# Expert stages from plain fp32 products instead of three fp32r passes of halves, with one half's second products behind the next half's first

## The chip, the cores and the metric

The kernel runs on one core of a Trainium2 chip. The metric is the device time of one launch in microseconds (us), the median of three timed runs. A profile of one further execution is at hand: for each engine it tells what ran when, and what it waited for.

## The reference

The program is a two-layer decoder on `x` of shape (2, 512, 128), in fp32, with a context of 154 rows. Only two of its six parts matter here, the two expert stages. Both start from a layer norm `h` of the residual `x`.

```python
# first expert stage, 8 experts, F = 512
h1 = relu(einsum('bth,ehf->betf', x, W1) + b1)
y  = einsum('betf,efh->beth', h1, W2) + b2
out = einsum('bte,beth->bth', gate, y)        # gate: softmax, kept while the sorted sum is below 0.8
# second expert stage, 8 experts and one shared, HALF = 192, top 2 of 8
for e in range(8):
    y = silu(xf @ wg[e].T) * (xf @ wu[e].T) @ w_down[e].T
    out = out + comb[:, e:e + 1] * y
shared = silu(xf @ sg_gate.T) * (xf @ sg_up.T) @ sg_down.T
```

Ahead of the first stage stands a linear attention and then a decoder of four layers (self attention, cross attention, feed-forward). Between the two stages stand a decayed attention and an attention with 16 heads.

## The kernel before

The tokens are two halves `b` of 512 each (one per batch row). The program is written engine by engine, with semaphores between the engines, and no scheduler moves anything: what stands first in an engine's block runs first. The eight PSUM banks are lent out by hand: `free(i)` waits until the last reader of bank `i` has read it, and `lend` names that reader.

**First products.** At the head of each expert stage `inputs()` turns the normed tokens by eight TensorE transposes into banks 6 and 7 (L1552). ScalarE copies them to `hT`, 128 features by 1024 tokens. In the kernel before it copies each bank twice (`halved_inputs`): first to `hTh` as fp32r (L1320), then to `hT` as fp32 (L1306). GpSimd then makes `hTl = hT - hTh` (`low_inputs`, L785). The weights of each expert get the same treatment: ScalarE rounds them to `wh` (L1329), GpSimd subtracts to `wl` (L779). `by_parts` then makes each first product from three matmuls that add up in one bank: `wh` by `hTh` (L1792), `wh` by `hTl` (L1793), `wl` by `hTh` (L1794). All of these sit in the tile `KHL`. In the first stage an expert has four such products for a half, of 128 rows and 512 columns, into banks 2 to 5 (`expert_up`); in the second stage also four, of 96 rows and 512 columns: two gates into banks 0 and 2, two ups into banks 1 and 3 or 4 and 5 (`glu_up`).

**Second products.** In the first stage ScalarE applies bias and relu (L1435, `probs`), and `expert_down` multiplies: for a half 16 plain fp32 matmuls of 128 by 128 by 128 into bank 6 or 7 (L1861). In the second stage ScalarE applies silu (L1515), VectorE multiplies gate and up (`glu_products`, L1238), and `glu_down` makes eight plain fp32 matmuls for a half (L2081). VectorE adds each half's result, times the gate, to `x` (`gated`, L1121, four instructions).

**Order on TensorE.** For each expert: first products of half 0, of half 1, second products of half 0, of half 1. With expert 0, the router's two plain fp32 products of 8 rows (L1836) stand behind the first products of half 0, and 8 small transposes of the logits (L1844) behind those of half 1. VectorE then works out the gates: `route0` in the first stage; in the second stage `route1`, which has the two `glu_products` of expert 0 among its steps, so that the second products of expert 0 wait for it.

**Loads.** SyncE's queue loads the weights of expert `e` when the second products of expert `e - 2` are done (`moe_down_full`, `glu_down_full`). One semaphore covers all that an expert needs.

```python
def by_parts(o, k, cols_, b):
    w = slice(b * S, (b + 1) * S)
    mm(o, wh[k][:, cols_], hTh[:, w], start=True, stop=False)
    mm(o, wh[k][:, cols_], hTl[:, w], start=False, stop=False)
    return mm(o, wl[k][:, cols_], hTh[:, w], start=False, stop=True)
```

Other places of the program already have plain fp32 products with 512 columns: the router (L1836) and the projections of the decayed attention (L1908, L1912, `w1a` by `hT`).

Of the kernel before, what the change touches and what calls it, by code (L numbers as in the profile page):

```python
# [13 lines left out]
P = 128  # L14
# [12 lines left out]
E = 8  # L27
# [140 lines left out]


def inputs_before():  # L170

    layers = B + sum(p.what == "turn" for step in ORDER.steps for p in step.pieces)
    return dict(moe=layers, glu=layers + 3 * B)


INPUTS = inputs_before()


# [29 lines left out]
def decoder(nc, a, out):  # L208
    ctx = ExitStack()
    with ctx:  # L210
# [143 lines left out]
        hTh, hTl = KHL[:, 0, :], KHL[:, 1, :]  # L354
        wh = [KHL[:, 2, k * FF:(k + 1) * FF] for k in range(2)] + [KHL[:, 4, 0:FF]]
        wl = [KHL[:, 3, k * FF:(k + 1) * FF] for k in range(2)] + [KHL[:, 4, FF:2 * FF]]

# [6 lines left out]
        class q:  # L364
# [18 lines left out]
            w_expert1 = sem("w_expert1")  # L383
            w_l1 = sem("w_l1")
# [65 lines left out]
            split_high = sem("split_high")  # L450
            split_ready = sem("split_ready")
# [55 lines left out]
        def _(sp):  # L507
# [31 lines left out]
            def load_expert0(k, e):  # L539
                w = (q.w_expert0, q.w_expert1)[k]  # L540
                sp.dma_start(ew1[k][:, :], a["W1"][e]).then_inc(w, 16)
                sp.dma_start(ew2[k][:, :].rearrange("p (c n) -> p c n", c=F0CH),
                             a["W2"][e].rearrange("(c p) n -> p c n", p=P)).then_inc(w, 16)
                sp.dma_start(eb1[k], a["b1"][e]).then_inc(w, 16)

            def load_expert1(k, e):
                w = (q.w_glu0, q.w_glu1)[k]
                sp.dma_start(gup[k][:, 0:2 * HALF], a["wup"][e]).then_inc(w, 16)
                sp.dma_start(gdn[k], a["wdn"][e].rearrange("(c p) n -> p c n", p=HP)).then_inc(w, 16)
# [26 lines left out]
            def loads(l, s):  # L576
# [8 lines left out]
                if s == 34:  # L585
# [4 lines left out]
                    else:  # L590
                        load_expert0(0, 0)
                if l + 1 < LAYERS and s == 36:
# [30 lines left out]
            load_expert0(1, 1)  # L623
            for k in range(2):
                load_expert1(k, k)
            for e in range(2, E):
# [13 lines left out]
        def _(pool):  # L640
# [135 lines left out]
            def low_weights(to, w, high):  # L776

                pool.wait_ge(q.split_high, see.next(q.split_high))
# [1373 lines left out]
```

## Time and profile before

| | |
|---|---|
| timed runs, us | 1340.53, 1341.22, 1349.2 (median 1341.22) |
| profiled execution, first to last instruction | 1334.7 us |
| what the median has beside that span | 6.5 us |
| TensorE / VectorE / ScalarE / GpSimd busy | 87% / 58% / 53% / 42% |
| first expert stage, from the first transpose to the last second product | 976.2 to 1089.6 us |
| second expert stage, likewise | 1232.3 to 1331 us |

No time of the profiled execution itself is given other than its span, so the span stands for it. Busy shares are an average over stages of different kinds. The chain of waits follows the last instruction back through whatever released each step. In the trace's rows a matmul's length is modelled and overlaps the next one's, so what a matmul costs in a stream is the distance from one start to the next. A plain fp32 matmul has two rows of its own kind (an "x32" of L2081 is 16 matmuls); an fp32r matmul and a transpose have one. A row's type column says "f32" for both kinds.

### The profile page before, as it was taken

The numbers are of one execution on the slowest core, as the hardware profiler recorded it, in microseconds if no ns is written. First come the engines' busy times: TensorE is split into PE (matmuls) and PEld (weight loads), VectorE is DVE, ScalarE is ACT, GpSimd is POOL, SyncE is SP. The second block draws the span as 40 slices with busy tenths as digits, with TensorE's granted clock in tenths as the row PEclk, the third lists the DMA queues.
The fourth block names the chain that finished last, engine by engine and source line by source line (L and its number), as shares of the span: only waits on it lengthen the run. The fifth ranks groups of instructions, "written<-read, shape, count | busy, mean of one in ns | idle before, by whom it ended". The sixth has DMA issues, their size and how long they took to land.

```text
span 1334.7 us, 21229 instructions
## 1 busy us (share of the span) xinstructions
PE 1161.6 (87%) x7374; PEld 766.2 (57%) x7374; DVE 779.1 (58%) x2164; ACT 706.8 (53%) x1889; POOL 554.6 (42%) x643
## 2 busy tenths in 40 slices
PE   4399998979999897999988899988669976897898
PEld 2255564655556566565556555555559964454687
DVE  7766655476665557666555766565352235775455
ACT  2177665547766536767543776655144433563332
POOL 2467543467754347766236677433221010111110
PEclk8699999999999999999999999999879988998899
DMA  4001010001111000200100020100111100000010
GB/s 139 16 10 17 17 40 9 25 1 39 25 17 41 25 1 1 47 17 17 41 25 1 1 49 17 33 1 1 48 52 33 49 0 1 1 1 1 9 36 26
DMA packets 60857, 31.00 MB, mean 23 GB/s; under 512 B 34260, under 2 KB 52049, under 8 KB 60753
## 3 DMA queue, kind: packets, MB, share of 16 engines
q1 hardware_dynamic: 60753, 29.64, 8.6%
q8 instruction: 62, 1.02, 0.4%
q14 instruction: 42, 0.34, 0.1%
HBM read 28.47 MB, written 1.16 MB: 22 GB/s over the span
## 4 chain that ended last, share of the span: by engine, by line
PE 69%; DVE 13%; POOL 6%; DMA 6%; ACT 4%; issue 2%; SPq 0%; POOLq 0%; DVEq 0%
PE bank L1644 11%; PE bank L1598 7%; PE bank L1704 7%; PE bank L1621 7%; PE bank L1861 4%; DMA dram_r<-recs 4%; PE bank L2081 3%; PE bank L1672 3%; PE bank L1792 3%; PE bank L1794 2%; PE bank L1793 2%; PE bank L1655 2%; PE bank L1590 2%; DMA recT<-dram_r 2%; PE bank L1675 1%
## 5 line engine op out<-in xcount | busy, mean ns | idle before, releaser
L937 DVE CUSTOM_DVE_ANT_0 bank<-bank,maskrow 128x512 f32<-128x512 f32 x256 | 172.1, 715 | 96.2 <-PE bank L1598 95.0
L1343 ACT ACTIVATE probs<-bank,tops 128x512 f32<-128x512 f32 x256 | 174.3, 685 | 99.0 <-DVE tops L937 98.3
L1355 ACT ACTIVATE KA<-bank 128x512 f32<-128x512 f32 x256 | 139.0, 600 | 25.2 <-PE bank L1621 20.5
L1598 PE MATMUL bank<-QR 64*128 64x512 f32 x768 | 126.1, 436 | 16.7 <-DVE rot L926 12.1
L1621 PEld LDWEIGHTS bank<-ident,probs 128*128 128x128 f32 x1024 | 117.0, 141 | 38.6 <-issue 26.3
L1644 PE MATMUL bank<-KA,Vs 128*64 128x512 f32 x512 | 135.4, 615 | 3.9 <-DVE AT L960 3.9
L1621 PE MATMUL bank<-ident,probs 128*128 128x128 f32 x1024 | 134.3, 274 | 2.3 <-ACT Vs L1315 2.3
L1339 ACT ACTIVATE probs<-bank,tops 128x154 f32<-128x154 f32 x256 | 96.5, 387 | 67.9 <-DVE tops L934 66.8
L925 DVE TENSOR_TENSOR rot<-bank,cos 128x512 f32<-128x512 f32 (+1 forms) x112 | 73.5, 656 | 63.8 <-PE bank L1675 54.6
L1598 PEld LDWEIGHTS bank<-QR 64*128 64x128 f32 x768 | 65.2, 189 | 44.2 <-issue 24.2
L703 POOL TENSOR_TENSOR rot<-rot,sin 128x512 f32<-128x512 f32 x48 | 61.2, 1276 | 61.9 <-DVE rot L926 61.9
L687 POOL TENSOR_TENSOR rot<-rot,sin 128x512 f32<-128x512 f32 (+1 forms) x48 | 53.3, 1110 | 77.8 <-DVE rot L926 77.7
L1121 DVE SCALAR_TENSOR_TENSOR x<-bank,gates,x 128x128 f32<-128x128 f32 x128 | 36.0, 344 | 82.6 <-PE bank L1861 68.1
L669 POOL TENSOR_TENSOR rstd<-var,neghalf 128x4 f32<-128x4 f32 x24 | 24.4, 1017 | 140.2 <-DVE var L984 139.9
L926 DVE STREAM_SHUFFLE rot<-bank 128x512 f32<-128x512 f32 (+1 forms) x112 | 78.5, 701 | 0.0
L960 DVE TENSOR_TENSOR AT<-bank,recT 128x512 f32<-128x512 f32 x64 | 43.1, 674 | 51.8 <-PE bank L1644 19.1
L1644 PE MATMUL bank<-KA,Vc 128*64 128x512 f32 (+1 forms) x256 | 72.4, 647 | 0.0
L1435 ACT ACTIVATE probs<-bank,W 128x512 f32<-128x512 f32 x64 | 43.8, 688 | 52.2 <-PE bank L1794 52.1
L764 POOL COPY xpad<-probs 128x52 f32<-128x52 f32 x128 | 25.0, 228 | 110.9 <-ACT probs L1339 110.9
L934 DVE TENSOR_REDUCE tops<-bank 128x2 f32<-128x308 f32 x128 | 54.9, 470 | 18.8 <-PE bank L1590 16.1
L705 POOL TENSOR_TENSOR rot<-rot 128x512 f32<-128x512 f32 x48 | 61.5, 1281 | 3.8
L709 POOL TENSOR_TENSOR QR<-rot,QR 128x512 fp32r<-128x512 f32 x48 | 61.4, 1279 | 3.8
(274 smaller groups left out, 2545.8 us busy)
## 6 DMA issues: line engine op xcount, KB each, us to landing
recT<-dram_r SPq DMA_DIRECT2D x56, 128.0 KB, 3.3
W<-in_W SPq DMA_DIRECT2D x8, 256.0 KB, 3.1
Vc<-in_wup SPq DMA_DIRECT2D x8, 192.0 KB, 2.4
W<-in_sWk SPq DMA_DIRECT2D x4, 256.0 KB, 4.2
W<-in_sWq SPq DMA_DIRECT2D x4, 256.0 KB, 4.4
W<-in_sWv SPq DMA_DIRECT2D x4, 256.0 KB, 4.7
wo<-in_sWo SPq DMA_DIRECT2D x4, 256.0 KB, 3.8
ck<-in_cWk SPq DMA_DIRECT2D x4, 256.0 KB, 2.8
```

The lines of the kernel that those rows point to most:

```text
L705: g.tensor_tensor(r[:, 0, :], r[:, 0, :], r[:, 1, :], ALU.add).then_inc(q.pool_step, 1)
L709: g.tensor_tensor(dst[:, 1, :], r[:, 0, :], dst[:, 0, :], ALU.subtract).then_inc(q.rope_ready, 1)
L925: v.tensor_tensor(o, i, tab, ALU.mult)
L926: v.stream_shuffle(r[:, 1, 0:w], src[:, 0:w], HALVES).then_inc(q.roped, 1)
L937: v.tensor_tensor_reduce(bank[i][:, :], bank[i][:, :], maskrow[:, u.b * S:(u.b + 1) * S], -SCALE, 3.0e38, ALU.add, ALU.min, tops[:, g % 4, ...
L1339: ins = c.activation(to[:, w], bank[i][:, w], ACT.Exp, bias=tops[:, g % 4, e, t:t + 1], accum_out=sums[:, n, e, 2 * k + t:2 * k + t + 1])
L1343: c.activation(to, bank[i][:, :], ACT.Exp, bias=tops[:, g % 4, e, 0:1], scale=-1.0, accum_out=sums[:, n, e, k:k + 1]).then_inc(q.probs_rea ...
L1355: c.activation(turned_self(u)[:, half, :, k * P:(k + 1) * P], bank[4 + half][:, :].rearrange("p (c t) -> p c t", t=P), ACT.Copy).then_inc( ...
L1598: ins = mm(bank[first + e][:, :], QH[rows_of(e), u.j, a, w], KH[rows_of(e), u.j, c, :], start=(n == 0), stop=(n == 2))
L1621: ins = turn(bank[4 + half][:, t * P:(t + 1) * P], ring[:, r + half, t * P:(t + 1) * P], ident[:, :])
L1644: ins = mm(bank[6][rows_of(e), :], vals, src, start=(k == 0), stop=(k == u.tiles - 1))
L1704: ins = mm(bank[i][:, t * P:(t + 1) * P], lhs(k, t), w[:, k, :], start=(k == 0), stop=(k == chunks - 1))
```

## The change

The first products of both expert stages are made as one plain fp32 matmul each, `W` by `hT`, straight from the loaded weights. `by_parts`, `split_weights`, `halved_inputs`, `low_weights` and `low_inputs` go, with the tiles in `KHL`; ScalarE copies each half once (`inputs`), and GpSimd has no part left in the expert stages but the norm's power. On TensorE the first products of half 0 of the next expert stand between the second products of half 0 and half 1 of this one. The weights' semaphores are parted in two for each slot, and SyncE loads the first matrix (and `b1`) of expert `e` as soon as expert `e - 2` is through with its own, the second matrix later, as before.

```diff
@@ SyncE
             for e in range(2, E):
+                sp.wait_ge(q.moe_up_ready, 2 * F0CH * (e - 1))
+                load_expert0(e % 2, e)
                 sp.wait_ge(q.moe_down_full, 2 * (e - 1))
-                load_expert0(e % 2, e)
+                load_second0(e % 2, e)
             for e in range(2, E):
+                sp.wait_ge(q.glu_up_full, 4 * (e - 1))
+                load_expert1(e % 2, e)
                 sp.wait_ge(q.glu_down_full, 2 * (e - 1))
-                load_expert1(e % 2, e)
+                load_glu_down(e % 2, e)
@@ GpSimd
             layers()
-            low_weights(wl[0], ew1[0][:, :], wh[0])
             norm_powers()
-            low_inputs(INPUTS["moe"])
-            for e in range(1, E):
-                low_weights(wl[e % 2], ew1[e % 2][:, :], wh[e % 2])
...
             last_attention()
-            g2 = slice(0, 2 * HALF)
-            low_weights(wl[0][:, g2], gup[0][:, g2], wh[0][:, g2])
             norm_powers()
-            low_inputs(INPUTS["glu"])
-            for e in range(1, E + 1):
-                k = e % 2 if e < E else 2
-                low_weights(wl[k][:, g2], gup[k][:, g2], wh[k][:, g2])
@@ ScalarE, first stage (the second likewise)
-            act.wait_ge(q.w_expert0, 48)
             act.wait_ge(q.weighed, 2 * UNITS * LAYERS)
-            split_weights(wh[0], ew1[0][:, :])
-            halved_inputs()
+            inputs()
...
-                if e + 1 < E:
-                    act.wait_ge((q.w_expert0, q.w_expert1)[(e + 1) % 2], 48 * ((e + 1) // 2 + 1))
-                    split_weights(wh[(e + 1) % 2], ew1[(e + 1) % 2][:, :])
@@ TensorE, first stage (glu_up likewise)
             def expert_up(e, b):
-                pe.wait_ge(q.split_ready, 2 + b if e == 0 else 3 + e)
+                pe.wait_ge((q.w_expert0, q.w_expert1)[e % 2], 32 * (e // 2 + 1))
+                if e == 0:
+                    hT_wait(b)
                 for j in range(F0CH):
                     free(2 + j)
-                    by_parts(bank[2 + j][:, :], e % 2, slice(j * P, (j + 1) * P), b).then_inc(q.moe_up_full, 1)
+                    mm(bank[2 + j][:, :], ew1[e % 2][:, j * P:(j + 1) * P], hT_of(b), start=True,
+                       stop=True).then_inc(q.moe_up_full, 1)
                     lend([2 + j], q.moe_up_ready)
...
             inputs()
+            expert_up(0, 0)
+            router(wr[:, 0, :])
             for e in range(E):
-                for b in range(B):
-                    expert_up(e, b)
-                    if e == 0 and b == 0:
-                        router(wr[:, 0, :])
-                    if e == 0 and b == 1:
-                        logits_turn()
+                expert_up(e, 1)
+                if e == 0:
+                    logits_turn()
                 if e == 1:
                     gates_turn()
-                for b in range(B):
-                    expert_down(e, b)
+                expert_down(e, 0)
+                if e + 1 < E:
+                    expert_up(e + 1, 0)
+                expert_down(e, 1)
                 if e == 1:
                     expert_biases()
```

The second stage's loop has the same form over its nine experts, without `gates_turn` and `expert_biases`.

On TensorE in the first stage, before, the end of one expert and the start of the next (`W`, `f` and `wo` are the tiles in which the experts' weights lie; a row "x32" is the 32 second products of both halves):

```order
L1792 MATMUL bank<-KHL 128x512
L1793 MATMUL bank<-KHL 128x512
L1794 MATMUL bank<-KHL 128x512
L1861 MATMUL bank<-W,probs 128x128 x32
L1792 MATMUL bank<-KHL 128x512
L1793 MATMUL bank<-KHL 128x512
L1794 MATMUL bank<-KHL 128x512
```

On TensorE in the first stage, in the changed kernel, from its first transposes to the second products of expert 1:

```order
L1507 MATMUL bank<-ident,nx 128x128 x8
L1800 MATMUL bank<-hT,W 128x512 x4
L1782 MATMUL bank<-hT,AT 8x512 x2
L1800 MATMUL bank<-hT,W 128x512 x4
L1790 MATMUL bank<-ident,recT 128x8 x8
L1810 MATMUL bank<-W,probs 128x128 x16
L1800 MATMUL bank<-hT,wo 128x512 x4
L1810 MATMUL bank<-W,probs 128x128 x16
L1800 MATMUL bank<-hT,wo 128x512 x4
L1820 MATMUL bank<-ident,gates 8x128 x8
L1810 MATMUL bank<-f,probs 128x128 x16
L1800 MATMUL bank<-hT,W 128x512 x4
```

Where twelve fp32r matmuls stood for a half, four plain ones stand, and the 32 second products of an expert come apart into two times 16 with the next expert's first four between them.

On TensorE in the second stage, in the changed kernel, from the small transposes of the logits on:

```order
L1790 MATMUL bank<-ident,recT 128x8 x8
L2036 MATMUL bank<-cv,probs 128x128 x8
L2020 MATMUL bank<-hT,Vc 96x512
L2025 MATMUL bank<-hT,Vc 96x512
L2020 MATMUL bank<-hT,Vc 96x512
L2025 MATMUL bank<-hT,Vc 96x512
L2036 MATMUL bank<-cv,probs 128x128 x8
```

The second products of expert 0, half 0, still stand directly behind the transposes of the logits; the first products of expert 1, half 0, have moved up ahead of those of half 1.

## Rows read from the trace of the kernel before

**Rows 1.** The page: part 1, busy time by engine, and part 4, the chain by engine.

```profile
PE 1161.6 (87%) x7374; PEld 766.2 (57%) x7374; DVE 779.1 (58%) x2164; ACT 706.8 (53%) x1889; POOL 554.6 (42%) x643
...
PE 69%; DVE 13%; POOL 6%; DMA 6%; ACT 4%; issue 2%; SPq 0%; POOLq 0%; DVEq 0%
```

**Rows 2.** Chain of waits, both expert stages: start us, length us, what.

```profile
1031.43 7.15 PE bank L1861 x64
1044.07 7.15 PE bank L1861 x64
...
1281.75 3.57 PE bank L2081 x32
1290.87 3.57 PE bank L2081 x32
```

**Rows 3.** Timeline of TensorE, decayed attention: start us, length us, engine, line.

```profile
1117.07 1.88 PE L1912 MATMUL bank<-hT,W 128*128 128x512 f32 x4
...
1118.78 1.05 PE L1916 MATMUL bank<-W,hT 128*128 128x128 f32 x8
```

**Rows 4.** Instructions of line L1836, the router: durations ns min/median/max, first and last start.

```profile
L1836 PE MATMUL bank<-hT,AT x8: 592/592/597, 984.9 to 1242.2; 128*8 128x512 f32 x8
```

**Rows 5.** Timeline at the starts of the two expert stages.

```profile
976.24 2.36 PE L1552 MATMUL bank<-ident,nx 128*128 128x128 f32 x8 [13.25 <-DVE nx L861]
978.56 2.51 POOL L785 TENSOR_TENSOR KHL<-hT,KHL 128x512 fp32r<-128x512 f32 x2 [2.28 <-ACT hT L1306]
979.87 0.80 PE L1792 MATMUL bank<-KHL 128*128 128x512 f32 x1 [1.27 <-POOL KHL L785]
...
1235.92 0.74 PE L1792 MATMUL bank<-KHL 128*96 128x512 f32 x1 [1.27 <-POOL KHL L785]
```

**Rows 6.** Timeline of VectorE beside GpSimd, ahead of the first stage and in the second.

```profile
968.27 1.26 POOL L779 TENSOR_TENSOR KHL<-W,KHL 128x512 fp32r<-128x512 f32 x1
968.35 1.73 DVE L1265 TENSOR_TENSOR nx<-nx,AT 128x512 f32<-128x512 f32 x1 [2.25 <-POOL nx L718]
970.84 0.69 DVE L1265 TENSOR_TENSOR nx<-nx,AT 128x512 f32<-128x512 f32 x1
...
1247.85 1.41 POOL L779 TENSOR_TENSOR KHL<-Vc,KHL 128x384 fp32r<-128x384 f32 x1 [10.74 <-ACT KHL L1329]
1248.43 1.38 DVE L1050 TENSOR_TENSOR QA<-QA,AT 128x512 f32<-128x512 f32 x1
```

**Rows 7.** Timeline, second stage, end of TensorE's wait for the first `glu_products`.

```profile
1249.85 1.28 DVE L1238 TENSOR_TENSOR probs<-probs,bank 96x512 f32<-96x512 f32 x2
...
1251.23 6.75 PE L2081 MATMUL bank<-cv,probs 96*128 96x128 f32 x32 [4.93 <-issue]
```

**Rows 8.** Stretches: length, busy us of PE, PEld, DVE, ACT, POOL, then TensorE's granted clock.

```profile
979.90:984.30 4.40, 4.40 (x10) 3.48 (x11) 0.00 (x0) 1.55 (x3) 1.17 (x1) 0.50 0.00 0
...
1096.80:1098.70 1.90, 1.90 (x8) 1.52 (x9) 1.45 (x6) 0.60 (x1) 0.00 (x0) 0.50 0.00 0
1098.70:1100.40 1.70, 1.70 (x3) 0.71 (x3) 0.00 (x0) 1.43 (x2) 0.00 (x0) 0.51 0.00 0
...
1220.20:1223.00 2.80, 0.00 (x0) 0.00 (x0) 2.59 (x17) 0.00 (x0) 0.00 (x0) 1.00 0.00 0
1223.20:1228.00 4.80, 4.11 (x11) 2.21 (x12) 0.00 (x0) 1.01 (x2) 1.96 (x2) 0.51 0.02 5
...
1235.90:1240.30 4.40, 4.38 (x11) 2.89 (x11) 0.00 (x0) 1.95 (x3) 1.21 (x1) 0.50 0.00 0
...
1246.30:1250.80 4.50, 0.00 (x0) 0.00 (x0) 4.30 (x8) 2.59 (x4) 1.41 (x1) 0.97 0.00 0
1250.80:1257.40 6.60, 6.17 (x29) 6.20 (x30) 5.00 (x14) 0.00 (x0) 0.00 (x0) 0.50 0.00 0
```

**Rows 9.** The page, part 5: ScalarE's relu of the first stage: busy us, mean ns.

```profile
L1435 ACT ACTIVATE probs<-bank,W 128x512 f32<-128x512 f32 x64 | 43.8, 688 | 52.2 <-PE bank L1794 52.1
```

**Rows 10.** Timeline of VectorE in the second stage: `gated` of one half.

```profile
1265.34 1.13 DVE L1121 SCALAR_TENSOR_TENSOR x<-bank,gates,x 128x128 f32<-128x128 f32 x4 [1.03 <-PE bank L2081]
```

More of the change, by code:

```diff
@@ L167 @@
 ORDER = Order()
[L170 to L176, printed above, removed]
 def biases(l):
@@ L383, in decoder @@
             w_expert1 = sem("w_expert1")
+            w_glu_down0 = sem("w_glu_down0")
+            w_glu_down1 = sem("w_glu_down1")
+            w_second0 = sem("w_second0")
+            w_second1 = sem("w_second1")
             w_l1 = sem("w_l1")
@@ L591, in loads @@
                         load_expert0(0, 0)
+                        load_second0(0, 0)
                 if l + 1 < LAYERS and s == 36:
@@ L774, in layers @@
                         parts(step.unit.l, step.g % 48)
-            def low_weights(to, w, high):
-                pool.wait_ge(q.split_high, see.next(q.split_high))
-                g.tensor_tensor(to, w, high, ALU.subtract).then_inc(q.split_ready, 1)
-            def low_inputs(after):
-                for b in range(B):
-                    w = slice(b * S, (b + 1) * S)
-                    pool.wait_ge(q.hT_ready, after + b + 1)
-                    g.tensor_tensor(hTl[:, w], hT[:, w], hTh[:, w], ALU.subtract).then_inc(q.split_ready, 1)
             def norm_powers():
@@ L1315, in values @@
                 c.activation(dst, src, ACT.Copy).then_inc(q.v_ready, 1)
-            def halved_inputs():
-                for b in range(B):
-                    act.wait_ge(q.hT_full, see.n["hT_full"] + 1)
-                    c.activation(hTh[:, b * S:(b + 1) * S], bank[6 + b][:, :], ACT.Copy)
-                    input_of(b, 6 + b, 1.0)
             def logits_out(bias):
@@ L2070, in glu_up @@
                     free(i)
-                    by_parts(bank[i][0:HP, :], n, slice(HALF + k * HP, HALF + (k + 1) * HP), b).then_inc(q.glu_up_full, 1)
+                    mm(bank[i][0:HP, :], gup[n][:, HALF + k * HP:HALF + (k + 1) * HP], hT_of(b), start=True,
+                       stop=True).then_inc(q.glu_up_full, 1)
                     lend([i], q.glu_ready)
@@ L2086, in _ @@
             inputs()
+            slots = [e % 2 for e in range(E)] + [2]
+            glu_up(0, 0, 0)
+            router(wr[:, 1, :])
             for e in range(E + 1):
-                n = e % 2 if e < E else 2
-                for b in range(B):
-                    glu_up(e, n, b)
-                    if e == 0 and b == 0:
-                        router(wr[:, 1, :])
-                    if e == 0 and b == 1:
-                        logits_turn()
-                for b in range(B):
-                    glu_down(e, n, b)
+                glu_up(e, slots[e], 1)
+                if e == 0:
+                    logits_turn()
+                glu_down(e, slots[e], 0)
+                if e < E:
+                    glu_up(e + 1, slots[e + 1], 0)
+                glu_down(e, slots[e], 1)
 def kernel(**inputs):
```

52 lines of the change are left out of this document (18 added, 34 removed).

## The prediction

> **What bounds the kernel now.** I read the page first, for which engine sets the end: TensorE is busy for 87% of the span and holds 69% of the chain [rows 1]. These are averages over unlike stages, so next the chain of waits inside the two stages that the change touches. There the second products of one expert begin 1044.07 - 1031.43 = 12.64 us after those of the expert before in the first stage, and 1290.87 - 1281.75 = 9.12 us in the second [rows 2]. Of these 7.15 and 3.57 us are second products, which leaves 5.49 and 5.55 us for the 24 fp32r matmuls of the first products: 0.229 and 0.231 us each, 0.69 us for a product made of three. The chain stays on TensorE from one to the next. So TensorE has no wait in the steady part of either stage, and the new order has no wait to fill there: all that counts is what the first products cost it. The exceptions are the stage starts, where TensorE waits for GpSimd's low halves [rows 5], and the gates of the second stage, where it waits 4.93 us [rows 7].
>
> **The price of a plain product.** The kernel has such matmuls of 512 columns elsewhere. Two of them (two rows each, x4) begin at 1117.07 and the next line at 1118.78 [rows 3]: 1.71 us for two, 0.855 us each, at full clock. That one matmul has two rows is seen at the router: the program makes four products there and the trace has eight rows [rows 4].
>
> The FP8 and Floating Point Precision page of the Trainium skill (TensorE Precision Notes) says that true fp32 takes four passes through the array. By that rule alone a plain product costs four thirds of three fp32r passes, 4 x 0.229 = 0.92 us as an estimate, and the sum below would grow by 136 x 0.06 = 8 us. The row has 0.855 us, so the trace agrees with the count of passes but not with a pass that is as dear as an fp32r matmul; the row decides.
>
> **First stage, steady.** Eight plain products are 8 x 0.855 = 6.84 us for an expert against 5.49: +1.35 us, and for eight experts **+10.8 us**. The bound below is 8 x 1.26, if the first product's late start by some 0.09 us is counted to its own side; above, nothing in the rows is dearer than 0.855.
>
> **Second stage, steady.** The products have 96 rows instead of 128 but the same 512 columns. The halves cost the same at 96 rows as at 128 (0.231 and 0.229 us), and the router's with 8 rows are no shorter [rows 4], so rows don't matter. 6.84 against 5.55 is +1.29 us, for nine experts **+11.6 us**. Together +22.4 us.
>
> **Stage starts.** The transposes begin at 976.24 and their rows end at 978.60, overlapping what follows by a little; ScalarE's copy of half 0 is done before that, GpSimd's low half lasts until 979.83, and the first product starts at 979.87 [rows 5]. Without the second copy and the subtraction the first product can follow the transposes, at about 978.5: -1.4 us. The second stage has the same 1.27 us of wait for the same instruction: -1.4 us. Together **-2.8 us**. Copy and subtraction of half 1 lie beside the products of half 0 and cost nothing before; nothing is late in their place, since the copy of half 1 ends some 0.7 us after the first product starts.
>
> **GpSimd beside VectorE.** While GpSimd subtracts for the first weights, VectorE's L1265 takes 1.73 us, its twin without a neighbour 0.69 [rows 6]. That VectorE work leads to the norm and the transposes, so **-1.0 us**. In the gate computation of the second stage L1050, 128 by 512 as well, takes 1.38 us beside GpSimd, twice that: TensorE waits for that chain, so **-0.7 us**, and its wait shrinks from 4.9 to 4.2 us [rows 6, 7]. Both GpSimd steps go.
>
> **The clock at the starts.** TensorE was granted half speed (0.50, 1.2 GHz) for 4.4 us from the first product on in both stages [rows 8]. Each microsecond there is half lost. In the decayed attention the transposes ran straight into products, without the gap, and the clock rose 1.7 us after the first product. The changed kernel has no gap either. So the half-speed stretch behind the first product lies between 1.4 and 4.4 us, which is worth 0 to 1.5 us for a stage. I take half, **-1.4 us** for both.
>
> The TensorE: Matmul & The Clock Gate page (Part 4, PE-mode transpose) says that transposes don't count as activity for the clock the way products do. By that rule the gap's end changes nothing and this term is nought. The rows speak against it: the clock rose 3.6 us after the first transpose, and the first 1.9 us of that were transposes alone.
>
> **The gates of the second stage.** Second products of expert 0, half 0, still stand first behind the logits' transposes, so the wait stays, and with it the half clock for 6.6 us after it, of which 3.3 us are lost [rows 8]. The clock fell 4.5 us into the pause, and the pause is now 4.2 us; but elsewhere it fell after 3 us of pause [rows 8]. Bounds 0 and -3.3 us; I take 0, as both pauses of that kind fell.
>
> **New waits.** SyncE has two more waits for each expert. Behind `moe_up_ready` stand `b1` and the second matrix; the loads are issued a full expert (over 10 us) before use, where before they were issued later than that. ScalarE needs 8 x 0.69 = 5.5 us for an expert of now 14 us [rows 9]. In the second stage VectorE must, after the second products of half 1 of the last expert, do `gated` (1.13 us, started 0.2 us after them) and two products (1.28 us) before TensorE has finished four plain products (3.42 us) [rows 7, 10]: 2.7 us, 0.7 to spare. Cost nought; if that cover were gone, see below. The tail after the last product is unchanged.
>
> **Sum.** +22.4 - 2.8 - 1.0 - 0.7 - 1.4 = **+16.5 us** on a span of 1334.7. The median of the runs is 6.5 us above that span, launch and end, which the change doesn't touch: 1341.2 + 16.5 = **1357.7 us**. A change of 1% (13.4 us) is about what a measurement here can tell from none.
>
> **Rivals.**
> A. *A plain product costs more in a dense stream than in the two that I read*, up to four thirds of the halves: 0.92 us. For it: the row is of two products only, and an expert now has four switches between shapes. Against it: the second products are plain too and run at 0.112 us a row for 128 columns, in streams of 64 rows. It gives +24: 1366 us. Chance 0.09.
> B. *VectorE becomes late in the second stage*, since `gated` of half 1 now stands between the first products of the next expert and their `glu_products`. For it: only 0.7 us to spare. Against it: nothing on VectorE has to be done in between. A microsecond over, eight experts, less the 0.7 spared, makes some +3: 1361 us. Chance 0.08.
> C. *The clock pays it back* (not slower by over 1%). Place: both stage starts and the pause at the gates. If the clock rises early at both starts (-3.0 in place of -1.4) and doesn't fall in the shortened pause (-3.3), the sum is 22.4 - 2.8 - 1.7 - 3.0 - 3.3 = +11.6: 1352.8 us. It decides once 3.1 us of these 4.9 are won. For it: the pause of 4.2 us is shorter than the 4.5 after which the clock fell. Against it: the pause of 3 us in which it fell. Chance 0.20.
> D. *The plain products are cheap*: if the two rows of the trace belonged to two products, one would cost 0.43 us and the stages would win 8 x 2.1 + 9 x 2.1 = 36 us, with the savings 42: 1299 us. The count of the router's rows excludes nearly all of it. Chance 0.02.
>
> **How the numbers follow.** The forecast, by plain products at 0.855 us with small savings at the starts, has 0.61. Slower by over 1%: forecast, A and B, 0.78. Within 1%: C, 0.20. Faster: D, 0.02. The range takes in C and B and the bounds of the clock terms, 1351.5 to 1363; A and D are left out.
>
> **What would show it.** In the changed kernel's chain the second products of neighbouring experts' same half should begin 14.0 and 10.4 us apart. Rows of L1800 and L2020 should stand 0.43 us apart, two to a product. The first product should follow the transposes without a wait for GpSimd, L1265 should take 0.69 us both times, and TensorE's wait at the gates 4.2 us. The forecast is wrong if the products stand closer or wider than that, or if a row of L2036 (second stage) waits for VectorE in the steady part.

## The result, and the profile of the changed kernel

The changed kernel took 1354.08 us (median of four runs, 1352.24 to 1356.26) against 1342.18 us for the kernel before (four runs on the same chip): a ratio of 1.0095, with a 95% interval of 1.0058 to 1.0133. It is slower by 12 us; forecast were 16.5 us, a time of 1357.7 us and a range that begins at 1351.5. On another chip the same pair gave 1340.24 and 1327.21 us, 13.0 us or 1.0106 [1.0087, 1.0126]. That it is slower is clear; whether by more than 1% is not, since the first ratio lies just under that line, the second just over it, and both intervals hold it. Times are compared below only within one chip: the medians of the kernel before lie between 1327 and 1342 us from chip to chip, and a single run on one more took 1324.6. One of its runs, on the chip of e9, took 1755.41 us at a granted clock of 0.615 and is left out of the ratio there.

The profiled execution of the changed kernel took 1352.24 us with a span of 1350.5, so its span is 15.8 us longer than the 1334.7 of before.

The page of the changed kernel, busy time by engine and the chain's shares, beside [rows 1]:

```profile
PE 1184.0 (88%) x7238; PEld 741.7 (55%) x7238; DVE 775.6 (57%) x2164; ACT 698.1 (52%) x1868; POOL 530.9 (39%) x622
...
PE 66%; DVE 13%; DMA 7%; POOL 6%; ACT 4%; issue 3%; SPq 1%; POOLq 0%; DVEq 0%
```

The page does not tell where the time came from. GpSimd and ScalarE do less and TensorE about the same share, in a longer span. The chain of waits does, beside [rows 2] (start, length, engine, what it writes, line):

```profile
1027.91 3.57 PE bank L1810 x32
1031.48 3.44 PE bank L1800 x8
...
1041.92 3.57 PE bank L1810 x32
...
1311.85 1.79 PE bank L2036 x16
...
1322.29 1.79 PE bank L2036 x16
```

A half of an expert in the first stage is 3.57 us of second products and 3.44 us of four first products (eight rows, two to a product). From expert to expert it is 1041.92 - 1027.91 = 14.01 us where it was 12.64; forecast was 13.99. In the second stage it is 1322.29 - 1311.85 = 10.44 us where it was 9.12; forecast was 10.41. TensorE is the whole chain in both, as before.

The starts of both stages in the timeline, beside [rows 5] (start, length, engine, line, operation; the bracket gives the idle time ahead of it and what ended that):

```profile
976.05 2.36 PE L1507 MATMUL bank<-ident,nx 128*128 128x128 f32 x8 [12.21 <-DVE nx L840]
...
978.21 5.39 PE L1800 MATMUL bank<-hT,W 128*128 128x512 f32 x8
...
1240.07 2.36 PE L1507 MATMUL bank<-ident,nx 128*128 128x128 f32 x8 [3.32 <-DVE nx L840]
...
1242.23 1.91 PE L2020 MATMUL bank<-hT,Vc 128*96 128x512 f32 x2
```

The first product starts 2.16 us after the first transpose in both stages and waits for nobody; before it was 3.63 us. GpSimd's part is gone from between them.

Stretches around the half speed, beside [rows 8] (from:to and length; busy us and instructions of TensorE, its weight loads, VectorE, ScalarE, GpSimd; granted clock; DMA share; GB/s):

```profile
978.20:982.00 3.80, 3.80 (x6) 1.64 (x6) 0.00 (x0) 1.42 (x3) 0.00 (x0) 0.53 0.01 2
1242.20:1244.90 2.70, 2.70 (x6) 1.03 (x5) 0.00 (x0) 2.40 (x3) 0.00 (x0) 0.55 0.00 0
1253.00:1257.20 4.20, 0.03 (x1) 0.00 (x0) 3.96 (x9) 2.05 (x3) 0.00 (x0) 0.72 0.17 47
1257.30:1261.90 4.60, 4.60 (x18) 3.99 (x19) 4.17 (x12) 0.00 (x0) 0.00 (x0) 0.52 0.01 4
```

TensorE's clock stood at 0.50 (1.2 GHz) from the first product on and rose to 2.4 GHz at 981.8 in the first stage, 3.6 us after the first product, and at 1244.6 in the second, 2.4 us after it. Before it was 4.4 us in both. In the pause at the gates it fell again, but earlier: at 1254.8, 1.8 us after the pause began at 1253.03 (the third stretch, 0.72 on average), where before it fell 4.3 us after the pause began [rows 8: 0.97 from 1246.30 to 1250.80]. TensorE then worked until 1261.7 at half speed.

The gates of the second stage in the timeline, beside [rows 7]:

```profile
1255.90 1.28 DVE L1217 TENSOR_TENSOR probs<-probs,bank 96x512 f32<-96x512 f32 x2
...
1257.28 3.75 PE L2036 MATMUL bank<-cv,probs 96*128 96x128 f32 x16 [4.25 <-issue]
```

The wait is 4.25 us instead of 4.93 (forecast 4.2), and VectorE's two products are what ends it, now as then. These 1.28 us of work need nothing from the gates: they stand behind most of the routing in VectorE's order. That is the lead that the experiments e4 and e5 follow.

Where the 15.8 us came from, by the times of the rows above and their counterparts:

| stretch | before | changed | difference | forecast |
|---|---|---|---|---|
| start to the first transposes of stage one | 976.24 | 976.05 | -0.2 | -1.0 |
| stage one, to its last second product | 112.9 | 122.1 | +9.2 | +8.7 |
| between the stages | 143.1 | 141.9 | -1.2 | 0 |
| stage two, from its transposes to its last second product | 98.6 | 106.7 | +8.1 | +8.8 |

The 112.9 ends with the last second product, at 1089.1; the table ahead of the prediction has 1089.6, where the next row ends.

### The profile page after: what moved, and what is told of

Same layout as the page of the kernel before. It is cut to its first block, busy times and chain, and to the rows that moved or that the text cites. A ratio compares the mean times of both kernels' runs of the same rounds, so it can differ in the third digit from the quotient of the medians.

```text
span 1350.5 us, 20913 instructions
## 1 busy us (share of the span) xinstructions
PE 1184.0 (88%) x7238; PEld 741.7 (55%) x7238; DVE 775.6 (57%) x2164; ACT 698.1 (52%) x1868; POOL 530.9 (39%) x622
## 4 chain that ended last, share of the span: by engine, by line
PE 66%; DVE 13%; DMA 7%; POOL 6%; ACT 4%; issue 3%; SPq 1%; POOLq 0%; DVEq 0%
PE bank L1599 11%; PE bank L1659 7%; PE bank L1553 6%; PE bank L1576 6%; DMA dram_r<-recs 5%; PE bank L1810 4%; PE bank L1800 4%; PE bank L2036 3%; PE bank L2020 2%; PE bank L1627 2%; PE bank L2025 2%; PE bank L1610 2%; DMA recT<-dram_r 2%; PE bank L1545 2%; PE bank L1918 1%
## 5 line engine op out<-in xcount | busy, mean ns | idle before, releaser
L662 POOL TENSOR_TENSOR rstd<-var,neghalf 128x4 f32<-128x4 f32 x14 | 14.4, 1032 | 222.1 <-DVE var L832 218.2
L669 POOL TENSOR_TENSOR rstd<-var,neghalf 128x4 f32<-128x4 f32 x24 | 24.5, 1019 | 140.5 <-DVE var L963 140.2
```

## The experiments

Ten runs follow: nine new kernels, and the changed kernel again. The theory: a plain product costs 0.86 us against 0.69 for three fp32r passes, and the new order by itself is worth nothing, since TensorE has no wait in the steady stages. The rivals: the order costs or gives something that the price hides, or the second stage is slow from VectorE's lateness.

Executions differ by some microseconds ahead of the first stage, but hardly within the two stages. So beside each median it helps to know how long the stretches took in the profiled execution: the first stage from its first transpose to its last second product, the stretch from there to the second stage's first transpose, and the second stage likewise (us).

| run | first products | first stage | between | second stage |
|---|---|---|---|---|
| before | halves | 112.9 | 143.2 | 98.6 |
| changed | plain | 122.1 | 142.0 | 106.7 |
| changed again | plain | 122.1 | 142.0 | 106.7 |
| e1 | plain | 122.1 | 142.0 | 106.7 |
| e2 | halves | 113.4 | 143.2 | 99.0 |
| e3 | halves, then plain | 112.9 | 143.2 | 106.7 |
| e4 | halves | 113.0 | 143.3 | 91.7 |
| e5 | plain | 122.1 | 142.0 | 100.3 |
| e6 | high halves only | 94.9 | 143.0 | 73.3 |
| e7 | high halves only | 85.8 | 143.1 | 83.8 |
| e8 | halves | 113.1 | 142.8 | 90.0 |
| e9 | halves | 111.1 | 144.0 | 90.3 |

### e1: plain products in the old order

The changed kernel, with the half-by-half order of TensorE undone in both stages:

```diff
             inputs()
-            expert_up(0, 0)
-            router(wr[:, 0, :])
             for e in range(E):
+                expert_up(e, 0)
+                if e == 0:
+                    router(wr[:, 0, :])
                 expert_up(e, 1)
...
                 expert_down(e, 0)
-                if e + 1 < E:
-                    expert_up(e + 1, 0)
                 expert_down(e, 1)
```

> Plain products and parted loads as in the changed kernel, but TensorE's order as before (both halves' first products, then both halves' second products). Theory (TensorE is never idle in the steady part, so only the price of a product counts): the same as the changed kernel within 2 us, some +12 us against the kernel before, 14.0 and 10.4 us from expert to expert. Rival (the new order is needed to hide a wait that plain products bring, or it costs shape switches): 4 us or more away from the changed kernel, with waits of TensorE in the steady part.

Measured: 1342.69 us (six runs) against 1327.58 (17 runs of the kernel before on that chip): 1.011 [1.0091, 1.0128]. Its chain:

```profile
1054.88 7.14 PE bank L1810 x64
...
1068.89 7.14 PE bank L1810 x64
...
1272.48 3.57 PE bank L2035 x32
...
1282.92 3.57 PE bank L2035 x32
```

14.01 and 10.44 us from expert to expert, to the hundredth what the changed kernel has, and all three stretches of the table are the same. The order is worth nothing here, and the whole loss is there without it.

### e2: the new order with the three passes kept

The kernel before, with the changed kernel's order on TensorE, its parted loads, and ScalarE's split of the next weights moved ahead of half 1:

```diff
@@ ScalarE (the second stage likewise)
                     expert_acts(e, b)
+                    if b == 0 and e + 1 < E:
+                        act.wait_ge((q.w_expert0, q.w_expert1)[(e + 1) % 2], 32 * ((e + 1) // 2 + 1))
+                        split_weights(wh[(e + 1) % 2], ew1[(e + 1) % 2][:, :])
-                if e + 1 < E:
-                    act.wait_ge((q.w_expert0, q.w_expert1)[(e + 1) % 2], 48 * ((e + 1) // 2 + 1))
-                    split_weights(wh[(e + 1) % 2], ew1[(e + 1) % 2][:, :])
@@ TensorE (the second stage likewise)
                 expert_down(e, 0)
+                if e + 1 < E:
+                    expert_up(e + 1, 0)
                 expert_down(e, 1)
```

> The other part alone: three passes of halves as before, but the next expert's first products of half 0 between the second products, loads parted, and the weights' rounding moved ahead of half 1's activations so that it is in time. Theory: no wait to fill, so within 2 us of the kernel before; 12.6 us from expert to expert in the first stage. Rival (VectorE or GpSimd becomes late in the second stage, where only 1.8 us of second products lie between): up to 0.7 us for an expert of the second stage, +3 to +6 us.

Measured: 1326.45 us (12 runs) against 1327.58: 1.0002 [0.9988, 1.0017], no difference. The chain in its second stage, one row for each half:

```profile
1252.34 1.90 PE bank L2097 x16
...
1257.01 1.78 PE bank L2097 x16
...
1261.57 1.90 PE bank L2097 x16
```

1261.57 - 1252.34 = 9.23 us for an expert, where before it was 9.12. The order alone adds 0.11 us there, and 0.05 in the first stage (1045.91 - 1033.22 = 12.69 for 12.64). It has twice as many changes between fp32r and plain fp32 in an expert, and plain products, which have no such change, don't show it (10.44 in either order). That the changes are the cause is likely and not shown: the extra time of the second stage stands in the rows of half 0 (1.90 us against 1.78), and both halves have the changes. Both parts together, e1 and e2, say that the change is slow by its first part and indifferent in its second.

### e3: plain products in the second stage alone

The kernel before, with the second stage's products plain in the old order; GpSimd's subtractions and ScalarE's splits of that stage go with them:

```diff
@@ TensorE, glu_up
-                pe.wait_ge(q.split_ready, E + 2 + (2 + b if e == 0 else 3 + e))
+                if n < 2:
+                    pe.wait_ge((q.w_glu0, q.w_glu1)[n], 32 * (e // 2 + 1))
+                if e == 0:
+                    hT_wait(b)
...
-                    by_parts(bank[2 * k][0:HP, :], n, slice(k * HP, (k + 1) * HP), b).then_inc(q.glu_gate_full, 1)
+                    mm(bank[2 * k][0:HP, :], gup[n][:, k * HP:(k + 1) * HP], hT_of(b), start=True,
+                       stop=True).then_inc(q.glu_gate_full, 1)
```

> Plain products in the second stage only, first stage and order as before. Theory (price by product, 0.855 against 0.69 us): second stage 10.4 us from expert to expert against 9.1, the stage some 8 us longer with the savings at its start, the first stage as before; half of the whole change. Rival (the cost is in the first stage, whose products have 128 rows): under 3 us.

Measured: 1336.04 us (six runs) against 1327.58, +8.5 us: 1.006 [1.0045, 1.0074]. Its chain:

```profile
1254.02 3.57 PE bank L2070 x32
...
1264.46 3.57 PE bank L2070 x32
```

10.44 us from expert to expert; in the untouched first stage the chain has the 12.64 us of before. The loss of the second stage stands without the first's. On the same chip e1, with both stages plain, was 15.1 us slower, which leaves 6.6 us to the first; by the table it is 9.2 us in that stage less 1.2 behind it.

### e6 and e7: can the new order pay at all?

In e1 and e2 the order had no wait to fill. To see it do something, the first products were made cheap: of the three passes only the one of the high halves is made, so that these two kernels leave out both passes with a low half. e6 has the order of before, e7 that of e2.

```diff
-                mm(o, wh[k][:, cols_], hTh[:, w], start=True, stop=False)
-                mm(o, wh[k][:, cols_], hTl[:, w], start=False, stop=False)
-                return mm(o, wl[k][:, cols_], hTh[:, w], start=False, stop=True)
+                return mm(o, wh[k][:, cols_], hTh[:, w], start=True, stop=True)
```

> The kernel before with only the pass of high by high halves in every first product; the two passes with low halves are left out, so the products are only as exact as fp32r. Theory: TensorE's first products cost 0.23 us each, but ScalarE's reading of a bank takes 0.69, so in the old order TensorE must wait for banks: some 10.4 us from expert to expert in the first stage instead of the 9.0 that the matmuls sum to. Rival (banks come free in time): 9.0 us.

> High by high halves only (both passes with low halves left out), in the changed order. Theory (the order is worth what TensorE waits for banks that ScalarE reads): 9.0 to 9.2 us from expert to expert in the first stage, 1 to 1.5 us less than with the old order, so some 8 us faster than that run in the first stage. Rival (no bank was waited for): no difference between the two orders.

One execution of each, on two chips: 1285.42 us (span 1283.6) for e6 and 1286.74 us (span 1285.0) for e7. The chain of e6, first stage and second:

```profile
1014.90 7.14 PE bank L1859 x64
...
1022.32 2.43 ACT probs L1435 x4
...
1025.29 7.14 PE bank L1859 x64
...
1237.34 3.81 PE bank L2079 x32
...
1243.81 3.81 PE bank L2079 x32
```

With cheap products ScalarE comes into the chain of the old order: 10.39 us from expert to expert. In the new order it is gone, and an expert takes 1015.83 - 1006.84 = 8.99 us:

```profile
1006.84 3.57 PE bank L1874 x32
...
1015.83 3.57 PE bank L1874 x32
```

So the order does what it is made for, 1.4 us an expert, where TensorE waits for the activations. In the second stage it loses: 1237.38 - 1230.00 = 7.38 us against 1243.81 - 1237.34 = 6.47. The timeline of e7 there:

```profile
1230.00 2.02 PE L2095 MATMUL bank<-cv,probs 96*128 96x128 f32 x16 [1.72 <-issue]
...
1234.84 1.12 DVE L1136 SCALAR_TENSOR_TENSOR x<-bank,gates,x 128x128 f32<-128x128 f32 x4 [1.65 <-PE bank L2095]
...
1236.00 2.48 DVE L1253 TENSOR_TENSOR probs<-probs,bank 96x512 f32<-96x512 f32 x4
...
1237.38 2.02 PE L2095 MATMUL bank<-cv,probs 96*128 96x128 f32 x16 [1.72 <-issue]
```

TensorE waits 1.72 us in every expert from the second on: VectorE's `gated` of half 1 stands ahead of the next half's products. That is rival B's mechanism, real, but only with cheap products. The 7.38 us hold where the clock stays at 1.00. Behind three of the waits it falls to half speed, though TensorE is back at work, and the expert then takes 1230.00 - 1221.02 = 8.98 us:

```profile
1224.30:1227.70 3.40, 3.40 (x22) 3.02 (x21) 0.57 (x3) 1.31 (x4) 1.01 (x1) 0.77 0.00 0
```

In all the order wins 9.1 us in the first stage and loses 10.5 in the second, which is the 1.4 us between the spans; what lies ahead of the stages and between them agrees within 0.1 us.

### e4: the products ahead of the routing, three passes kept

A third question came from the gates: is the wait there removable? In the kernel before, VectorE's two `glu_products` are moved ahead of the routing. Nothing else is changed.

```diff
             def route1():
 
+                glu_products(0)
+                glu_products(1)
                 dve.wait_ge(q.router_full, see.next(q.router_full))
...
                 beaten_by(logits)
-                glu_products(0)
                 beaten_count()
-                glu_products(1)
```

> The kernel before, but in the second stage VectorE multiplies gate and up of expert 0 (both halves) ahead of the gates' computation instead of between its steps. Theory (TensorE's pause of 4.9 us and the half clock of 6.6 us after it are set by that chain): the pause ahead of the first second products shrinks to about 1 us, a wait of 2 to 3 us appears ahead of expert 1's second products, the clock does not fall; 4 to 6 us faster than the kernel before. Rival (the gates are late instead and hold the same time): no gain, the wait moves to expert 1.

Measured: 1322.12 us (six runs) against 1327.58, -5.5 us: 0.9951 [0.9933, 0.9968]. Timeline and one stretch of it:

```profile
1238.30 0.66 PE L1844 MATMUL bank<-ident,recT 8*128 8x8 f32 x8
1238.89 3.84 PE L2081 MATMUL bank<-cv,probs 96*128 96x128 f32 x32
...
1248.98 3.81 PE L2081 MATMUL bank<-cv,probs 96*128 96x128 f32 x32 [0.70 <-issue]
```

```profile
1239.00:1243.00 4.00, 4.00 (x34) 3.89 (x35) 3.83 (x8) 2.55 (x4) 1.42 (x1) 1.00 0.00 0
```

The second products start right behind the small transposes. The pause is down from 4.93 us to 0.70 at expert 1, and the granted clock stays at 1.00: the half speed behind the pause has gone with it. From the stage's first transpose to the second products of expert 1 it took 1248.98 - 1224.95 = 24.0 us, against 31.1 in the kernel before: 7 us saved at the place itself, and the second stage is 7.0 us shorter in the table. That lies within the interval of the whole (0.9933 to 0.9968 is 9 to 4 us).

### e5 and the changed kernel again

The same move of `glu_products` in the changed kernel (its diff is e4's), and beside it the changed kernel as it is, on a second chip.

> The changed kernel once more, beside the kernel before on the same chip. Theory (price of the plain products, order free): a ratio between 1.009 and 1.012, that is 12 to 16 us, the same as plain products in the old order (1.011). Rival (the new order wins some 3 us back, which is why the first comparison gave 11.9 and the one with plain products alone 15.1): a ratio of 1.009 or less here, clearly under 1.011.

> The changed kernel with VectorE's two glu products of expert 0 ahead of the gates' computation. Theory (TensorE's pause and the clock that falls with it are worth the same whatever the products are): 4 to 6 us faster than the changed kernel, some 9 us slower than the kernel before. Rival (the plain order has already hidden part of it behind expert 1's first products): 2 us or less.

Measured, on one chip with 1327.21 us for the kernel before (11 runs): the changed kernel 1340.24 us (1.0106 [1.0087, 1.0126]), e5 1335.43 us (1.0062 [1.0044, 1.0081]). The move gives 4.8 us here (6.4 in the second stage by the table), as it gave 5.5 in e4. In e5's timeline the second products no longer have a wait in their row:

```profile
1242.66 2.05 PE L2036 MATMUL bank<-cv,probs 96*128 96x128 f32 x16
```

Even so the plain products stay slower than the kernel before. So the loss isn't a matter of this pause.

### e8: three moves in the kernel before

e4's move; GpSimd's norm power ahead of the subtraction for the first weights; and the first four products of a stage in another order of passes, so that the two passes without the low half of the input are made for all four banks before TensorE waits for GpSimd.

```diff
@@ GpSimd
             layers()
-            low_weights(wl[0], ew1[0][:, :], wh[0])
             norm_powers()
+            low_weights(wl[0], ew1[0][:, :], wh[0])
@@ TensorE, for expert 0 and half 0 of both stages
+                for i, rows_, to, cols_, full, read in outs:
+                    free(i)
+                    mm(to, wh[0][:, cols_], hTh[:, w], start=True, stop=False)
+                    mm(to, wl[0][:, cols_], hTh[:, w], start=False, stop=False)
+                pe.wait_ge(q.split_ready, rows_)
+                for i, rows_, to, cols_, full, read in outs:
+                    mm(to, wh[0][:, cols_], hTl[:, w], start=False, stop=True).then_inc(full, 1)
+                    lend([i], read)
```

> The kernel before with three moves and all its halves: glu products of expert 0 ahead of the gates, GpSimd's first low weights behind the norm's power instead of ahead of it, and in each stage's first four products the pass that needs the low tokens last, behind eight others. Theory: -5.5 (measured alone), -1.0 (VectorE's step ahead of the first stage back to 0.69 us), -1.3 for each stage start: 8 to 9 us faster than the kernel before. Rival (the starts are set by something else than GpSimd's 1.27 us): 5 to 6 us, no more than the first move alone.

Measured: 1317.52 us (six runs) against 1327.21, -9.7 us: 0.9924 [0.9905, 0.9943]. But one of the moves went only half as it should:

```profile
964.91 3.29 DVE L861 TENSOR_SCALAR nx<-x,mv,rstd 128x128 f32<-128x128 f32 x8
966.08 1.12 PE L1552 MATMUL bank<-ident,nx 128*128 128x128 f32 x4 [12.21 <-DVE nx L861]
966.09 1.26 POOL L779 TENSOR_TENSOR KHL<-W,KHL 128x512 fp32r<-128x512 f32 x1
...
968.26 1.11 PE L1552 MATMUL bank<-ident,nx 128*128 128x128 f32 x4 [1.07 <-DVE nx L861]
...
969.03 0.78 PE L1853 MATMUL bank<-KHL 128*128 128x512 f32 x1
```

GpSimd's subtraction now falls beside VectorE's L861, the input of the transposes. These eight instructions took 3.29 us, and half 1's transposes came 1.07 us late. The first product starts 2.95 us after the first transpose, and 2.33 in the second stage where no such neighbour is. The neighbour was moved, not removed.

The first stage as a whole won nothing by it: 113.1 us against 112.9. Later in it, in the first products of expert 2 and with TensorE at work throughout, the clock fell for 3.4 us, which it did not do there in the kernel before:

```profile
1002.60:1006.00 3.40, 3.40 (x10) 2.66 (x9) 0.00 (x0) 1.88 (x3) 0.00 (x0) 0.51 0.01 1
```

At half speed 3.4 us cost 1.7, about what the earlier start and an earlier rise of the clock had won. Why it fell isn't shown. The gain of e8 that the profile shows is the second stage's 8.6 us.

### e9: the subtraction where both engines are idle

If that reading is right, the subtraction must go to a place where VectorE isn't waited for: in GpSimd's work of the last layer, ahead of the power for its last half.

```diff
                 if p.what in ("sout", "cout", "down"):
+                    if (p.what, p.l, p.b) == ("down", LAYERS - 1, 1):
+                        low_weights(wl[0], ew1[0][:, :], wh[0])
                     power_of(p.b)
...
             layers()
             norm_powers()
-            low_weights(wl[0], ew1[0][:, :], wh[0])
```

> The kernel with the three moves, but GpSimd's first low weights stand where both GpSimd and VectorE are idle, ahead of the last layer's last norm, instead of behind the norm's power, where they lengthened VectorE's eight scalings from 2.35 to 3.29 us. Theory (the two engines slow each other whenever both work): the scalings are back at 2.35 us, L1265 stays at 0.69, the first product follows the first transpose by about 2.2 us instead of 2.95, the stage is 1 us shorter than in the run with three moves, and 10 us are saved against the kernel before. Rival (VectorE's longer time there had another cause): 3.3 us again and no gain over the three moves.

Measured: 1321.28 us (six runs, 1318.21 to 1324.09) against 1335.0 (ten runs) on that chip: 0.9892 [0.9864, 0.992]. The theory forecast 10 us and the medians are nearly 14 apart, on a chip where the kernel before varies from 1331 to 1345 us; by the table the two stages are 10.1 us shorter and the stretch between them 0.8 longer. The timeline:

```profile
965.66 0.69 DVE L1266 TENSOR_TENSOR nx<-nx,AT 128x512 f32<-128x512 f32 x1 [2.25 <-POOL nx L720]
...
971.36 2.35 DVE L862 TENSOR_SCALAR nx<-x,mv,rstd 128x128 f32<-128x128 f32 x8
...
972.52 2.36 PE L1553 MATMUL bank<-ident,nx 128*128 128x128 f32 x8 [12.21 <-DVE nx L862]
...
974.86 0.77 PE L1854 MATMUL bank<-KHL 128*128 128x512 f32 x1
```

VectorE's eight instructions are back at 2.35 us, its addition at 0.69, and the first product starts 2.34 us after the first transpose. e9 is faster than both kernels. Its first stage is 2.0 us shorter than e8's, where 1 was forecast: the clock didn't fall within it a second time. The stretch behind the first stage is 1.2 us longer. So whether e9 is as a whole faster than e8 is open: they ran on two chips and their intervals (0.9864 to 0.992, 0.9905 to 0.9943) overlap.

## Why the prediction was right, and where it was off

The direction and the mechanism hold, and the time lies in the range: plain products cost what the forecast said. The line of 1% that it drew between its own case and rival C is not settled by the medians (0.95% on one chip, 1.06% on the other). C's mechanism, a clock that doesn't fall at the gates, did not happen. The steps:

**Price of a plain product.** Forecast 0.855 us from two products at the end of another stage [rows 3]. Four take 3.44 us in the chain, 0.86 each. With it both stages' steps came out within 0.03 us (14.01 for 13.99, 10.44 for 10.41). In e1 they are the same in the other order, in e3 in one stage alone. Rival A (0.92) and rival D (0.43) are excluded. The two rows for one product and the sameness of 96 and 128 rows hold too.

The estimate that the section TensorE Precision Notes of the FP8 and Floating Point Precision page of the Trainium skill gave, 0.92 us from four passes, is 0.06 us too high in these rows: 0.86 is 3.76 times 0.229.

**Stage starts.** Forecast -1.4 us each, measured 3.63 - 2.16 = -1.47 each. 

**The clock at the starts.** Half speed lasted 3.6 and 2.4 us behind the first product instead of 4.4, which is worth 0.4 + 1.0 = 1.4 us, the value taken. The two differ by 1.2 us, so the half that was taken for both fits neither, and their sum came out by luck. The difference is not the scatter of executions: the changed kernel again, e1 and e5 have 3.6 to 3.7 and 2.4 us too. Why the two starts differ isn't shown. Nor is it shown that the closed gap alone did it, as the kind of product changed with it. Where fp32r products follow the transposes without a wait for GpSimd, the clock rose 2.8 and 3.6 us after the first product (e8), and 3.4 and 4.3 (e9).

By the rule that the prediction took from the Trainium skill's page TensorE: Matmul & The Clock Gate (Part 4, PE-mode transpose) the term would have been 0. The 3.6 and 2.4 us in place of 4.4 don't agree with that.

**The clock at the gates.** Taken at 0 with a bound of -3.3. The clock did fall, as taken. But the half speed behind the pause, TensorE at work, was 1261.7 - 1257.28 = 4.4 us where it was 6.2 (1251.23 to 1257.4), so half of 1.8, -0.9 us, was won. The half-speed stretch is as long as before (1254.8 to 1261.7 against 1250.5 to 1257.4), but it begins 1.8 us into the pause instead of 4.3, so more of it lies where TensorE does nothing. The step failed by that much: it asked only if the clock falls, and not when. Its bound was a little wide too: the 6.6 us of [rows 8] begin in the pause, and TensorE lost half of 6.2, 3.1 us. The argument for rival C, that a pause of 4.2 us is shorter than the one in which the clock fell, doesn't hold: it fell after 1.8 us. A clock that doesn't fall is what e4 shows, where the pause is gone.

**GpSimd beside VectorE.** At the gates the forecast -0.7 came out (4.25 us of wait for 4.93). At the first stage the row itself came out: both VectorE instructions take 0.69 us, and TensorE's wait ahead of the transposes is 12.21 us where it was 13.25.

```profile
L1244 DVE TENSOR_TENSOR nx<-nx,AT x2: 691/692/693, 969.2 to 970.7; 128x512 f32<-128x512 f32 x2
```

The minimum, mean and maximum (ns) of the two are alike; before, one of them took 1.73 us [rows 6]. But of that -1.0 us only -0.2 is seen at the transposes, as the same VectorE instructions began 0.85 us later in this execution. The code ahead of them is the same; that is a difference of two executions, and the other profiles put the first transposes anywhere between 964 and 972.5 us, on several chips.

**Between the stages: a term put at nothing.** The -1.2 us there is no such difference. All four executions with plain products in the first stage have 142.0 us, and the eight with halves in it 142.8 to 144.0. It arises in the decayed attention, whose code did not change. Its products behind the second pause, before and in the changed kernel:

```profile
1108.16 4.87 PE L1922 MATMUL bank<-QA 128*128 128x512 f32 x8 [4.96 <-DVE Vs L1143]
...
1117.14 3.71 PE L1872 MATMUL bank<-QA 128*128 128x512 f32 x8 [3.90 <-DVE Vs L1122]
```

Before, the granted clock rose at 1100.3, 3.5 us after this part's first transpose, and had fallen again by 1107.3, so that these eight products ran at half speed. In the changed kernel it rose only 5.7 us after the transpose, at 1111.5, and fell again at 1118.3, with the products already running. From this part's transposes to the next ones it takes 40.8 us before and 39.55 to 39.6 in the four plain executions. Why the clock rose later there isn't shown. But a change can move the clock's falls in work that it doesn't touch; the prediction had no term for that.

**New waits.** None appeared. VectorE at the end of an expert in the second stage:

```profile
1318.96 1.13 DVE L1100 SCALAR_TENSOR_TENSOR x<-bank,gates,x 128x128 f32<-128x128 f32 x4 [4.17 <-PE bank L2036]
1320.13 1.88 DVE L1217 TENSOR_TENSOR probs<-probs,bank 96x512 f32<-96x512 f32 x3
...
1322.13 1.95 PE L2036 MATMUL bank<-cv,probs 96*128 96x128 f32 x16
```

TensorE goes on at 1322.13 without a wait. Rival B didn't come true; e7 shows that it would have with shorter products.

**From the span to the median: the term that was mis-sized.** The steps sum to +16.5 us on the span and +15.8 was measured. That they are so close is partly luck: -1.2 between the stages and -0.9 at the gates were not forecast, and they more than made up for the 0.8 us of the first transposes that didn't show and 0.4 for products at 0.86 in place of 0.855 us. The point was nonetheless 3.6 us too high, by the step "the median of the runs is 6.5 us above that span, launch and end, which the change doesn't touch". What lies around a span is 1352.24 - 1350.5 = 1.7 us, and 1.7 to 1.8 us in every profiled run of this study. So the profiled execution of before took some 1334.7 + 1.7 = 1336.4 us, less than any of its timed runs, which lay at 1340.5 or above; whether it ran on their chip isn't on record. 1336.4 + 16.5 = 1352.9 us is what the steps predict for the changed kernel's profiled execution, and it took 1352.24. The other 4.8 us of the 6.5 lie between one execution and others. On another chip the spans of the kernel before were 1323.1 to 1323.4 us at a mean granted clock of 0.951 to 0.953, and 1327.8 to 1328.1 at 0.945; on the chip of e1 they ran from 1323.6 to 1330.6 with 0.951 to 0.948 at those ends, so the clock tells only a part. The two medians are 12 us apart (13.0 on the other chip, 15.1 for e1). The stretches of the table give 9.2 - 1.2 + 8.1 = 16 us from the first transposes on, alike in four executions. Why the medians show some 1 to 4 us less isn't shown.

## What to carry to other kernels

Price a product by the distance between the starts of two in a stream, on an engine that doesn't wait: here 0.43 us for a row of plain fp32 with 512 columns, two rows to a product, against 3 x 0.229 us for the passes of halves. Saving ScalarE's and GpSimd's work pays only where TensorE waits for it, and so does a new order: in this kernel that was at the stage starts and the gates, not in the 17 experts. The clock's falls moved with the change too, worth about a microsecond in the decayed attention, so look at the granted clock also behind the code that was changed. Look first at each wait of the bound engine and ask which instruction ends it and why that stands where it does; two lines moved on VectorE brought 5 us, and plain first products, with the reordering, cost 12 to 13.

## What was unexpected of the hardware

- A GpSimd subtraction of 384 or 512 columns lengthens what VectorE does beside it, and not only additions: 0.69 became 1.73 us in [rows 6], and eight `tensor_scalar` of 128x128 went from 2.35 to 3.29 us in e8. e9 shows both gone when the operation is elsewhere. Not every GpSimd operation does it: beside the norm's power of four columns (L662, 1.03 us) the same eight take 2.36 us in e4.
- Changing between fp32r and plain fp32 is perhaps not free in a dense stream: the order with twice as many changes cost 0.05 and 0.11 us an expert in e2, and nothing where all products are plain.
- A pause of TensorE costs more than its length: in e4 4.2 us less of wait came with 3 us less lost to half speed behind it.
- The clock can fall with TensorE at work throughout: in e8 it stood at 0.51 for 3.4 us inside the first products of expert 2, which costs as much as a wait of 1.7 us.
- Two single executions of one kernel on one chip differ by up to 6, 7 and 14 us of span on the three chips with many runs. A term of 1 us is read from the rows of its own place, and not from the totals.
